# The third attention's first batch interleaved with the last expert outputs, its second batch's tiles turned two steps ahead

**Profiler page.** The page is one execution under the profiler, slowest core; times in us unless marked ns, Lnnn a source line. Parts: engine busy times, 40 slices in busy tenths (PEclk is TensorE's granted clock), DMA queues, the critical chain, the costliest instruction groups (busy, mean ns, idle before and its releaser), DMA issues.

```text
span 491.7 us, 10956 instructions
## 1 busy us (share of the span) xinstructions
PE 467.9 (95%) x3891; PEld 333.7 (68%) x3895; DVE 336.6 (68%) x934; ACT 261.8 (53%) x915; POOL 106.1 (22%) x231
## 2 busy tenths in 40 slices
PE   8999999999999999998999999997999998999976
PEld 4655688888888888886833344785967674666653
DVE  1555878888999888887764443677975556667633
ACT  3444787888877777766700122415865333444431
POOL 1000011111224222320020001034226011244332
PEclk9999999999999999999999999999999999999999
DMA  8910400000000000001354532340000000000000
GB/s 218 320 63 3 171 1 2 1 2 2 2 1 2 1 1 1 3 0 52 108 157 170 162 107 66 98 117 1 1 1 1 1 1 1 4 3 2 3 24 23
DMA packets 12886, 23.35 MB, mean 47 GB/s; under 512 B 2016, under 2 KB 5056, under 8 KB 12448
## 3 DMA queue, kind: packets, MB, share of 16 engines
q1 hardware_dynamic: 12432, 22.33, 14.6%
q10 hardware_dynamic: 400, 0.31, 0.2%
HBM read 22.05 MB, written 0.59 MB: 46 GB/s over the span
## 4 chain that ended last, share of the span: by engine, by line
PE 83%; DVE 8%; ACT 3%; issue 3%; POOL 3%; POOLq 0%; ACTq 0%; DVEq 0%
PE psum L598 14%; PE psum L668 11%; PE psum L648 6%; PE psum L1180 5%; PE psum L1597 3%; PE psum L1183 3%; PE psum L1511 3%; PE psum L669 3%; PE psum L1498 3%; PE psum L286 2%; PE psum L1360 2%; PE psum L309 2%; PE psum L1690 2%; PE psum L1733 2%; PE psum L323 2%
## 5 line engine op out<-in xcount | busy, mean ns | idle before, releaser
L623 ACT ACTIVATE E<-psum,nm 128x154 f32<-128x154 f32 x288 | 110.2, 394 | 49.2 <-DVE nm L613 26.2
L598 PE MATMUL psum<-G,xT 128*128 128x308 f32 x256 | 82.5, 428 | 0.0
L668 PE MATMUL psum<-VOM,PT 128*128 128x128 f32 x576 | 76.4, 275 | 0.5 <-DVE X L687 0.4
L668 PEld LDWEIGHTS psum<-VOM,PT 128*128 128x128 f32 x576 | 70.0, 192 | 1.0 <-DVE X L687 1.0
L623 ACT ACTIVATION_READ_ACCUMULATOR E<-psum,nm 128x1 f32 x288 | 60.1, 209 | 0.0
L635 DVE TENSOR_TENSOR NM<-E,rr 128x512 f32<-128x512 f32 x72 | 50.0, 694 | 2.5
L655 ACT ACTIVATE PT<-psum 128x640 f32<-128x640 f32 x72 | 50.5, 702 | 1.6 <-PE psum L649 1.6
L598 PEld LDWEIGHTS psum<-G,xT 128*128 128x128 f32 x256 | 41.8, 191 | 10.5 <-issue 5.8
L648 PE MATMUL psum<-cf_sb,NM 128*128 128x128 f32 x288 | 43.7, 274 | 3.8 <-ACT PT L655 2.3
L648 PEld LDWEIGHTS psum<-cf_sb,NM 128*128 128x128 f32 x288 | 34.0, 141 | 19.0 <-issue 9.1
L217 POOL TENSOR_SCALAR ve<-mv 128x1 f32<-128x1 f32 x40 | 8.8, 219 | 143.7 <-DVE mv L213 142.9
(11 more groups left out here) (274 smaller groups left out, 903.6 us busy)
## 6 DMA issues: line engine op xcount, KB each, us to landing
VOM<-r_rows SPq DMA_DIRECT2D x32, 256.0 KB, 3.6
VOM<-r_rows SPq DMA_DIRECT2D x32, 128.0 KB, 3.0
w_sb<-in_w SPq DMA_DIRECT2D x1, 2056.0 KB, 7.2
w_sb<-in_w SPq DMA_DIRECT2D x1, 1610.0 KB, 12.3
w_sb<-in_w SPq DMA_DIRECT2D x1, 1024.0 KB, 10.0
w_sb<-in_w SPq DMA_DIRECT2D x5, 192.0 KB, 7.2
w_sb<-in_w SPq DMA_DIRECT2D x3, 256.0 KB, 6.7
X<-in_x SPq DMA_DIRECT2D x1, 512.0 KB, 12.2
```

What stands on the lines that cost most here:

```text
L598: mm = pe.matmul(dst, lhs, G[l % 2][:, t // TPB, h:h + 2, :], start=True, stop=(l != 1))
L623: a = act.activation(E[:, u % 2, j, 0:KEYS], sview(u)[j // 2][:, (j % 2) * KEYS:(j % 2 + 1) * KEYS], ACT.Exp, bias=nm[:, u % 2, j:j + 1], ...
L668: pe.matmul(o, PT[:, u % 2, j, :], VOM[l % 2][:, t // TPB, 4 * g + j, :], start=(g == 0 and j == 0), stop=False)
```

**Starting point.**

| what | value |
|---|---|
| median of three runs | 494.21 us |
| profiled execution, its own time | 493.45 us |
| its span | 491.7 us |
| TensorE busy | 467.9 us, 95% |
| VectorE busy | 336.6 us, 68% |
| ScalarE busy | 261.8 us, 53% |
| GpSimd busy | 106.1 us, 22% |
| share of TensorE in the chain that ended last | 83% |
| one maximum of a tile's scores (L608, VectorE), mean | 796 ns |
| main part of one scaling (L635, VectorE), mean | 694 ns |

**Task.**

```python
x = x + jnp.tanh(g_ffn[1]) * _L1_ffn_ref(_layernorm(x), ...)      # ends with
    mixed = attn[:, :, None, :] * rw[..., None]                   # 16 experts, 64 wide
    return jnp.einsum('bted,edc->btc', mixed, o_proj)

x = x + jnp.tanh(g_xattn[2]) * _L2_xattn_ref(_layernorm(x), ctx_768, Wq, Wk, Wv, Wo, bo)
    qp, kp, vp = q @ Wq.T, kv @ Wk.T, kv @ Wv.T                   # 4 heads of 32
    attn = softmax(einsum('bhqd,bhkd->bhqk', qh, kh) * 32 ** -0.5)
    ctx = einsum('bhqk,bhkd->bqhd', attn, vh).reshape(b, lq, 128)
    return ctx @ Wo.T + bo
x = x + jnp.tanh(g_ffn[2]) * _L2_ffn_ref(_layernorm(x), ...)
```

**Patch.** The function `first2` and the loop of `attention([2])` are replaced by `a2_step`, one function for all engines with a step i for each tile. Steps -3 to 2 stand inside the expert outputs o = 10 to 15, so that scores of tiles 0, 1 and 2 are issued after outputs 13, 14 and 15. The statistics of tiles 0 and 1 now stand ahead of the weighing of output 10. The first batch's queries go to PSUM bank 7, those of the second batch to bank 6, and the query's copy stands at the head of ScalarE's step (for tile 4: between the exponentials of tile 3). The first transposition of probabilities waits for the addition of the second batch's expert outputs, since both use bank 4; on VectorE that addition and the statistics of tiles 4 and 5 stand ahead of the maximum of tile 2. The statistics, applications and transpositions of tiles 4 to 7 follow in steps 2 to 5.

```diff
--- before.py
+++ after.py
@@ -639,8 +639,8 @@
         u = UNIT0[l] + UNITS[l] * t + g
         pe.wait_ge(S["probs"], u + 1)
         pe.wait_ge(S["pt_sb"], u + 2)
-        if l == 2:
-            pe.wait_ge(S["q_sb"], min(t + 4, TILES))
+        if l == 2 and t == 0:
+            pe.wait_ge(S["q_sb"], TPB)
         if u == 0:
             pe.wait_ge(S["vom_sb"], 16)
             pe.wait_ge(S["vor_sb"], 8)
@@ -746,16 +746,15 @@
 
     def qbank(l, t):
 
-        return bank[5][:, P:2 * P] if l == 2 and t >= 2 else bank[6][:, 0:P]
+        return bank[7 if l == 2 and t < TPB else 6][:, 0:P]
 
     def pe_q(pe, l, t):
 
         if l < 2:
             return
         pe.wait_ge(S["xt_sb"], TILES * l + t + 1)
-        if l == 2 and t >= 2:
+        if l == 2 and t < TPB:
             pe.wait_ge(S["q_sb"], t)
-            pe.wait_ge(S["pt_sb"], UNIT0[2] + 2 + max(t - 4, 0))
         else:
             bank6(pe, "q_sb", TILES * (l - 2) + t + 1)
         pe.matmul(qbank(l, t), w(f"wq{l}"), xT[:, t % 2, :], start=True, stop=True).then_inc(S["q_psum"], 1)
@@ -813,8 +812,6 @@
             if kind == "pe":
                 if 0 <= i < n:
                     pe_scores(eng, *us[i])
-                if layers == [2] and 2 <= i + 2 < TILES:
-                    pe_q(eng, 2, i + 2)
                 if 2 <= i < n + 2:
                     pe_turn(eng, *us[i - 2])
                 if 3 <= i < n + 3:
@@ -824,8 +821,6 @@
                     act_exp(eng, *us[i], half=0)
                 if 2 <= i < n + 2:
                     act_pt(eng, *us[i - 2])
-                if layers == [2] and 2 <= i + 2 < TILES:
-                    act_q(eng, 2, i + 2)
                 if 0 <= i < n:
                     act_exp(eng, *us[i], half=1)
             if kind == "dve":
@@ -1130,20 +1125,82 @@
 
     A1_REST = 3
 
-    def first2(eng, kind, o):
-
+
+
+    def a2_step(eng, kind, i):
+        first, scores, late, later = 0 <= i + 3 < TPB, 0 <= i < TILES, TPB <= i + 1 < TILES, TPB < i + 2 < TILES
+        if kind == "pe":
+            if 0 <= i + 2 < TPB:
+                pe_q(eng, 2, i + 2)
+            if first:
+                pe_xT(eng, 2, i + 3)
+            ahead(eng, kind, 2, i)
+            if scores:
+                pe_scores(eng, 2, i, 0)
+            if i == 3:
+                pe_xT(eng, 2, TPB)
+            if i >= 4 and late:
+                pe_q(eng, 2, i + 1)
+            if i == 2:
+                eng.wait_ge(S["xupd"], XDONE["f1"])
+            if i >= 2:
+                pe_turn(eng, 2, i - 2, 0)
+            if i == 3:
+                pe_q(eng, 2, TPB)
+            if i >= 3:
+                pe_pv(eng, 2, i - 3, 0)
+            if later:
+                pe_xT(eng, 2, i + 2)
+        if kind == "act":
+            if 0 <= i + 2 < TPB:
+                act_q(eng, 2, i + 2)
+            if first:
+                act_xT(eng, 2, i + 3)
+            ahead(eng, kind, 2, i)
+            if i == 3:
+                act_xT(eng, 2, TPB)
+            if i >= 4 and late:
+                act_q(eng, 2, i + 1)
+            if scores:
+                act_exp(eng, 2, i, 0, half=0)
+            if i >= 2:
+                act_pt(eng, 2, i - 2, 0)
+            if i == 3:
+                act_q(eng, 2, TPB)
+            if scores:
+                act_exp(eng, 2, i, 0, half=1)
+            if later:
+                act_xT(eng, 2, i + 2)
         if kind == "dve":
-            if 10 <= o <= 12:
-                dve_a_apply(eng, 2, o - 10)
-            if 8 <= o <= 11:
-                dve_a_stats(eng, 2, o - 8)
-        elif kind == "pool":
-            if 10 <= o <= 13:
-                pool_xbias(eng, 2, o - 10)
-            if 8 <= o <= 11:
-                pool_ln(eng, ln_index(2, o - 8))
-        elif 9 <= o <= 12:
-            prepare(eng, kind, [2], o - 14)
+            if i >= 4:
+                dve_xupd(eng, 2, i - 4)
+            if i == 2:
+                dve_f1_done(eng, 1)
+                eng.memset(mr[:, :, :], -1.0)
+                dve_a_stats(eng, 2, TPB)
+                dve_a_stats(eng, 2, TPB + 1)
+            if i == 3:
+                dve_a_apply(eng, 2, TPB)
+            ahead(eng, kind, 2, i)
+            if scores:
+                dve_max(eng, 2, i, 0)
+            if 1 <= i <= TILES:
+                dve_norm(eng, 2, i - 1, 0)
+            if later:
+                dve_a_apply(eng, 2, i + 2)
+            if i >= 3 and i + 3 < TILES:
+                dve_a_stats(eng, 2, i + 3)
+        if kind == "pool":
+            if i == 2:
+                pool_ln(eng, ln_index(2, TPB))
+                pool_ln(eng, ln_index(2, TPB + 1))
+            if i == 3:
+                pool_xbias(eng, 2, TPB)
+            ahead(eng, kind, 2, i)
+            if later:
+                pool_xbias(eng, 2, i + 2)
+            if i >= 3 and i + 3 < TILES:
+                pool_ln(eng, ln_index(2, i + 3))
 
     def first3(eng, kind, b, k):
 
@@ -1344,11 +1401,18 @@
             if kind == "dve":
                 if o == 8:
                     dve_f1_done(eng, 0)
+                    dve_a_stats(eng, 2, 0)
+                    dve_a_stats(eng, 2, 1)
+                if 10 <= o < 9 + TPB:
+                    dve_a_apply(eng, 2, o - 9)
                 if o + 2 < 16:
                     dve_f1_out(eng, o + 2)
-            first2(eng, kind, o)
-        if kind == "dve":
-            dve_f1_done(eng, 1)
+                if o == 9:
+                    dve_a_apply(eng, 2, 0)
+                if 9 <= o < 7 + TPB:
+                    dve_a_stats(eng, 2, o - 7)
+            if o >= 10:
+                a2_step(eng, kind, o - 13)
 
     def pe_f1_out(pe, o):
         b, e = divmod(o, 8)
@@ -2072,8 +2136,17 @@
             rest1(pool, "pool")
             pool_pre1_g2(pool)
             for o in range(8, 16):
-                first2(pool, "pool", o)
-            attention([2], pool, "pool", -1, 1)
+                if o == 8:
+                    pool_ln(pool, ln_index(2, 0))
+                    pool_ln(pool, ln_index(2, 1))
+                if 9 <= o < 9 + TPB:
+                    pool_xbias(pool, 2, o - 9)
+                if 9 <= o < 7 + TPB:
+                    pool_ln(pool, ln_index(2, o - 7))
+                if o >= 10:
+                    a2_step(pool, "pool", o - 13)
+            for i in range(3, TILES + 1):
+                a2_step(pool, "pool", i)
             a2_tail(pool, "pool")
             pool_pre1_3(pool)
             for n in range(NF2):
@@ -2093,7 +2166,8 @@
             for b in range(B):
                 act_f1_qkv(act, b)
             f1_second(act, "act")
-            attention([2], act, "act", -1, 1)
+            for i in range(3, TILES + 1):
+                a2_step(act, "act", i)
             a2_tail(act, "act")
             act_f2(act)
             act_attention3(act)
@@ -2111,9 +2185,8 @@
                     dve.wait_ge(in_w[3], 16)
                     dve.tensor_scalar(bq_s[:, :], w("bq3"), SCALE[3], None, ALU.mult)
             f1_second(dve, "dve")
-
-            dve.memset(mr[:, :, :], -1.0)
-            attention([2], dve, "dve", -1, 1)
+            for i in range(3, TILES + 1):
+                a2_step(dve, "dve", i)
             a2_tail(dve, "dve")
             dve_f2(dve)
             dve_attention3(dve)
@@ -2128,7 +2201,8 @@
             for b in range(B):
                 pe_f1_qkv(pe, b)
             f1_second(pe, "pe")
-            attention([2], pe, "pe", -1, 1)
+            for i in range(3, TILES + 1):
+                a2_step(pe, "pe", i)
             a2_tail(pe, "pe")
             pe_f2(pe)
             pe_attention3(pe)
```

**Forecast.** TensorE was taken to bound the kernel, with 3.7 us idle where the change acts; 3.7 - 0.8 - 0.9 - 0.9 = 1.1 us gained gave 493.1 us, range 491.3 to 495.0 us.

**Effect.** The kernel needs nearly the same time, 0.26% more.

The changed kernel takes 494.91 us (median of 20 runs) against 493.7 us for the kernel before beside it; the ratio is 1.0026, 95% interval 1.0019 to 1.0033. That is 1.2 to 1.3 us slower. The profiled execution took 494.51 us, with a span of 492.7 us.

A forecast was written before the change was run, and what follows sets the result against it.

The forecast's parts named there:

- 3.7 us of idle TensorE: Start of the third attention: about 3.7 us of TensorE idle time, which scores of tiles 0 to 2 would partly fill.
- the first turn of probabilities: On TensorE, still waiting for the second batch's expert addition on VectorE: about 0.8 us of new idle time.
- tile 4's norm behind that addition: Tile 4's norm, turn and query start only after the addition and pass three engines before its scores: about 0.9 us.
- what the late tiles cost: Full steps of tiles 4 to 7: added norms let VectorE set two or three steps, about 0.3 us each, 0.9 us.
- The other side that was named: Expert outputs and third attention: VectorE delays every output and score beyond the gaps' gain, about 495.5 us; slower chance 0.18.

**Why the prediction was wrong.**

**The cause.** The forecast was a gain of 1.1 us, to 493.1 us, with 491.3 to 495.0 us as the range. The change made the kernel 0.26% slower instead (1.2 to 1.3 us; 494.91 us against 493.7 us): inside the range, but the other way. The reason is that the second batch's tiles (4 to 7, of 128 positions each), normed and transposed later, two steps ahead of their scores instead of three, put TensorE behind VectorE and ScalarE in the steps where it had been full. That half of the change alone, set into the kernel before, lengthened the stage from expert output 8 to the next layer's first up-projection from 40.02 to 42.35 us and the kernel by 0.51% (0.34 to 0.68%). In it tile 4's scores even started 0.34 us sooner, and the loss came behind them: 21.44 us from there to the up-projection, as in the whole change (21.43 us), against 18.77 us before. The other half, scores between the expert outputs, gave back 0.93 us, which left 41.42 us.

**Right: there was a gap to fill, and only part comes back.** The prediction counted 3.7 us of idle TensorE at the start of the attention and took off 0.8 us for the first turn of probabilities, which waits for the second expert addition, and 0.9 us for tile 4's norm behind that addition, which leaves 2.0 us gained when tile 4's scores start. Measured, those scores start 1.26 us sooner in the stage. The two waits were near their sizes: 0.61 us at the turn, and 1.07 + 0.17 = 1.24 us at tile 4's transposition and query. But 1.3 us of the 3.7 lay beside the expert outputs (323 to 334 us) and were not filled: TensorE was busy 9.72 of 11 us there before and 9.73 after. A wait of 0.74 us before expert output 10, behind the statistics moved ahead of its weighing, was missing from the sum. With those statistics put back the wait came at tile 0's transposition, as 0.98 us, and the stage grew by another 0.45 us: TensorE waits for VectorE there in either order.

**Wrong: what the late tiles cost.** The prediction priced this as VectorE's rate: with a norm in each step VectorE would take 3.2 to 3.3 us in place of 2.92, 0.3 us lost in each of three steps, 0.9 us in all. From the start of tile 4's scores to the next layer's first up-projection the kernel before takes 18.77 us and the changed one 21.43 us: 2.66 us lost, three times the term. 2.0 - 0.9 = 1.1 gained became 1.26 - 2.66 = -1.40. The step that failed was to add up VectorE's busy time and take that as the pace of the late steps. It came out too small in the one step that VectorE did set, and it left out a chain through ScalarE and a shared PSUM bank that cost most in the next:

- From tile 4's scores to tile 5's the changed kernel takes 3.56 us, the kernel before 2.93: 0.63 us lost. Here the mechanism was right and its size was not: from tile 4's maximum (345.07 us) to tile 5's (348.58 us) VectorE worked without a pause, 3.51 us, and TensorE waited 0.26 us for the norm of tile 6.
- From tile 5's scores to tile 6's it takes 4.72 us against 3.03: 1.69 us lost. TensorE waits 0.17 us for the norm of tile 7 and 0.90 us before the next layer's transposition y. There VectorE was not the limit: before tile 6's maximum it stood idle for 1.62 us, waiting for TensorE.
- The wait of 0.90 us is a chain through one bank. Tile 7's norm was applied at 350.29 us (342.40 before), transposed at 350.69 into bank 6, and copied by ScalarE only at 351.47, behind the second half of tile 5's exponentials; y uses bank 6 too and stood ahead of tile 6's scores, whose query had been copied long before. With y moved behind the scores and the turn, 0.81 us of the stage came back and the kernel stood at 1.0014 of before (1.0003 to 1.0025).
- Of the 2.32 us lost in these two steps the three waits are 1.33. The starts of the matmuls give the rest: the transpositions of tiles 6 and 7, done ahead of tile 4's scores in the old order (at 341.26 and 345.20 us), take 0.48 us here; the first matmuls behind the two waits for a norm no longer overlap the matmuls before them, 0.32 us; 0.19 us is spread over the other starts. The last 0.34 us are lost behind tile 6's scores.

The Trainium skill (PSUM — Partial Sum Buffer, section "Engine vs sequencer instructions") says that matmuls start and complete in program order. The trace agrees: the query of tile 6 was copied at 348.89 us and its scores started at 352.05 us, right behind the y that had waited.

**The other side that was named**, with a chance of 0.18 for a loss of over 0.2%, was VectorE delaying every output and score; it had the sign and came near the time (495.5 us against 494.91 us). That nearness is in part luck: scores of tiles 0 to 5 all start sooner in the stage than before, the loss begins only behind tile 4's scores, and the largest wait there was for ScalarE's copy out of a shared bank.

**What stays open.** The front half was not timed by itself; its 0.93 us is the difference of two stages with the late half in both. With y moved, 0.59 us of the stage's loss remain, and no run removes them. A trial that normed tiles 4 to 7 without waiting for the expert addition and transposed them at the old pace brought tile 4's scores to tile 6's down to 6.93 us, but took 1.0062 of before: tile 4's query copy then waited in a chain behind that addition, TensorE stood for 1.96 us, and tile 4's scores started 3.61 us later in the stage than in the changed kernel. So it is not shown that an order exists in which the front gain is kept whole.

**What to carry to other kernels.**

Before you move work out of a gap's neighbourhood, ask where what it displaces, and what must run ahead of it, will land: here a gain of 1.26 us in steps with idle time was paid with 2.66 us in steps that had none. Price a moved operation by the chain it puts ahead of the bound engine (producer, copy, shared bank, next in the queue), not by the producer's busy time alone. And give an operation that nobody needs soon, such as the next layer's transposition, a place behind the one that sets the pace when both hang on one buffer.

**What the runs showed of the hardware.**

In the profiled execution of the trial with the freed norms TensorE waited 1.96 us, from 340.77 to 342.73 us; from 332 us to that wait it had worked with shorter ones (0.90 us at most). From 344 to 346 us the granted clock was 0.50, that is 1.2 GHz, and from 346 to 348 us the mean was 0.70, though TensorE was busy throughout. Eight matmuls of one tile's output took 1.80 us there against 1.06 us at the full clock. No run shows which of the waits lowered the clock, and it is not why that kernel was slow: two of its five executions had a mean clock of 1.00 over the whole kernel and took 496.45 and 496.59 us, within the 496.43 to 497.00 us of all five. In the changed kernel, whose longest wait in the stage is 1.07 us, the clock was 1.00 in all three stretches from 323 to 355 us.
